# LayerNorm and projections in one stage, with rows turned by DMA and the first weights asked for in quarters

## The edit

The stage of its own for LayerNorm goes away. One stage does both: rows are taken in 8 blocks of 512 and LayerNorm of block n+1 runs on VectorE and ScalarE between the evictions of block n, in group 0 alone. A normalised tile of 128 x 2048 is turned by a DMA from SBUF to SBUF on SyncE's queue, and the turned block is stored in DRAM for groups 1 to 3. Each core's x is rolled so that its own rows are the first two blocks; they are normalised once. K and Q are computed with the weights as the stationary operand, so they come out turned, with real and imaginary halves in tiles of their own (R and I); RoPE works on 128 x 512. All eight PSUM banks form one ring. V is evicted by ScalarE instead of VectorE. K and Q are stored by the queue of GpSimd, which also loads the weights. The first V and K weights are asked for in four quarters each, with a semaphore each.

```diff
     inp("x", [S, D])
-    inp("xq", [QR, D])
...
+    inp("cosT", [128, S])
+    inp("sinT", [128, S])
...
+    scratch("s_xT", [S // 512, 128, NHC * 512])
+    scratch("s_k", [H // 2, 2, 128, S])
+    scratch("s_q", [H // 2, 2, 128, QR])
...
-def phase_layernorm1(nc, stack, d, const):
...
+def phase_project(nc, stack, d, const):
...
+    NBK = S // 512
+    NG = H // 4
+    NX = 4
+    xin = [sb(f"xin{i}", D, F32) for i in range(NX)]
+    ln = [sb(f"lnsb{i}", D) for i in range(3)]
+    xT = [sb(f"xT{i}", NHC * 512) for i in range(2)]
+    w = [sb(f"wslot{i}", NHC * 512) for i in range(4)]
+    cosF, sinF = ([sb(f"{n}{i}", 512, F32) for i in range(2)] for n in ("cosF", "sinF"))
+    rc, rs, ic, is_ = (sb(n, 512, F32) for n in ("rcos", "rsin", "icos", "isin"))
+    KQ = [[sb(f"KQ{i}{n}", 512) for n in "RI"] for i in range(2)]
+    V = [sb(f"Vb{i}", 2048) for i in range(2)]
+    psP = [sc.enter_context(nc.psum_tensor(f"psP{i}", [128, 512], F32)) for i in range(8)]
+    stat = const["stat"]
...
+    SLOT = {"k": (0, 3, 1, 2), "v": (1, 2, 0, 3), "q": (2, 0, 3, 1)}
+    def tiles_of(blk):
+        first = ["v0", "v1", "v2", "v3", "k0R", "k0I", "k1R", "k1I"]
+        later = ["k0R", "k0I", "v0", "v1", "k1R", "k1I", "v2", "v3"]
+        own_rows = ["q0R", "q0I", "q1R", "q1I"] if blk < 2 else []
+        return first, later, own_rows
+    tiles = []
+    for g in range(NG):
+        for blk in range(NBK):
+            first, later, own_rows = tiles_of(blk)
+            for kind in (first if g == 0 else later) + own_rows:
+                tiles.append((g, blk, kind))
...
+    pairs = [t_ for t_ in range(NTL) if tiles[t_][2][-1] == "R"]
...
+    def load_weight(p, g, kind):
+        src = d["w" + kind + "T"].rearrange("(hc p) d -> p hc d", p=128)
+        p.dma_start(out=w[SLOT[kind][g]][:, :].rearrange("p (hc c) -> p hc c", c=512),
+                    in_=src[:, :, g * 512:(g + 1) * 512]).then_inc(w_in[SLOT[kind][g]], 16)
...
     with nc.Block() as block:
+        @block.gpsimd
+        def _(p):
+            for kind in "vk":
+                for piece in range(4):
+                    src = d["w" + kind + "T"].rearrange("(hc p) d -> p hc d", p=128)
+                    p.dma_start(
+                        out=w[SLOT[kind][0]][:, piece * 2048:(piece + 1) * 2048].rearrange("p (hc c) -> p hc c", c=512),
+                        in_=src[:, 4 * piece:4 * piece + 4, 0:512]).then_inc(piece_in[kind][piece], 16)
+            load_weight(p, 0, "q")
+            load_weight(p, 1, "k")
+            pair = 0
+            for g in range(NG):
+                for blk in range(NBK):
+                    n = NBK * g + blk
+                    if g == 0:
+                        for t4 in range(4):
+                            p.wait_ge(turned[t4], 16 * (blk + 1))
+                        p.dma_start(out=d["s_xT"][blk], in_=xT[n % 2][:, :]).then_inc(xT_out[n % 2], 16)
+                    if g + 1 < NG and blk == 2:
+                        p.wait_ge(projected, last_of_kind[g, "q"] + 1)
+                        load_weight(p, g + 1, "v")
+                    while pair < len(pairs) and tiles[pairs[pair]][:2] == (g, blk):
+                        kind = tiles[pairs[pair]][2]
+                        p.wait_ge(roped, 2 * pair + 2)
+                        dst = d["s_k" if kind[0] == "k" else "s_q"][2 * g + int(kind[1])]
+                        for c in range(2):
+                            p.dma_start(out=dst[c, :, blk * 512:(blk + 1) * 512],
+                                        in_=KQ[pair % 2][c][:, :]).then_inc(kq_out[pair % 2], 16)
+                        pair += 1
+                if g + 1 < NG:
+                    p.wait_ge(projected, last_of_block[g, NBK - 1] + 1)
+                    load_weight(p, g + 1, "q")
+                    if g + 2 < NG:
+                        load_weight(p, g + 2, "k")
+            for i in range(2):
+                p.wait_ge(kq_out[i], 32 * len(range(i, len(pairs), 2)))
         @block.sync
         def _(sp):
...
+            def load_x(i):
+                if i >= NX:
+                    sp.wait_ge(applied, i - NX + 1)
+                sp.dma_start(out=xin[i % NX][:, :], in_=d["x"][i * 128:(i + 1) * 128, :]).then_inc(x_in[i % NX], 16)
+            def load_tables(n):
+                blk = n % NBK
+                if n >= 2:
+                    sp.wait_ge(mults, 2 * len([t_ for t_ in pairs if t_ <= last_of_block[divmod(n - 2, NBK)]]))
+                for tab, name in ((cosF, "cosT"), (sinF, "sinT")):
+                    sp.dma_start(out=tab[n % 2][:, :],
+                                 in_=d[name][:, blk * 512:(blk + 1) * 512]).then_inc(tab_in[n % 2], 16)
+            for i in range(NX):
+                load_x(i)
+            load_tables(0)
+            load_tables(1)
+            for i in range(NT):
+                blk, t4 = divmod(i, 4)
+                sp.wait_ge(applied, i + 1)
+                if blk >= 2 and t4 == 0:
+                    sp.wait_ge(projected, last_of_block[0, blk - 2] + 1)
+                    sp.wait_ge(xT_out[blk % 2], 16 * (blk // 2))
+                sp.dma_start_transpose(
+                    out=xT[blk % 2][:, :].rearrange("p (c q) -> p c q", q=512)[:, :, t4 * 128:(t4 + 1) * 128],
+                    in_=ln[i % 3][:, :]).then_inc(turned[t4], 16)
+                if i + NX < NT:
+                    load_x(i + NX)
+                if t4 == 3 and blk >= 2:
+                    load_tables(blk)
+            for n in range(NBK, NBK * NG):
+                blk = n % NBK
+                sp.wait_ge(projected, last_of_block[divmod(n - 2, NBK)] + 1)
+                sp.wait_ge(xT_out[n % 2], 16 * (NBK // 2))
+                sp.dma_start(out=xT[n % 2][:, :], in_=d["s_xT"][blk]).then_inc(xT_in[n % 2], 16)
+                load_tables(n)
+        @block.tensor
+        def _(t):
+            for t_, (g, blk, kind) in enumerate(tiles):
+                n = NBK * g + blk
+                W = w[SLOT[kind[0]][g]]
+                X = xT[n % 2]
+                if t_ == first_of_kind[g, kind[0]] and (g or kind[0] == "q"):
+                    t.wait_ge(w_in[SLOT[kind[0]][g]], 16 * weight_count(g, kind[0]))
+                if g:
+                    if kind == "k0R":
+                        t.wait_ge(xT_in[n % 2], 16 * ((n - NBK) // 2 + 1))
+                elif kind[0] == "v":
+                    t.wait_ge(turned[int(kind[1])], 16 * (blk + 1))
+                if t_ >= 8:
+                    if t_ - 8 in v_index:
+                        t.wait_ge(v_copied, v_index[t_ - 8] + 1)
+                    else:
+                        t.wait_ge(mults, half_index[t_ - 8] + 1)
+                for hc in range(NHC):
+                    if t_ == first_of_kind[g, kind[0]] and g == 0 and kind[0] != "q" and hc % 4 == 0:
+                        t.wait_ge(piece_in[kind[0]][hc // 4], 16)
+                    if kind[0] == "v":
+                        q0 = hc * 512 + int(kind[1]) * 128
+                        m = t.matmul(psP[t_ % 8][:, :], X[:, q0:q0 + 128], W[:, hc * 512:(hc + 1) * 512],
+                                     start=(hc == 0), stop=(hc == NHC - 1))
+                    else:
+                        c0 = hc * 512 + int(kind[1]) * 256 + (128 if kind[2] == "I" else 0)
+                        m = t.matmul(psP[t_ % 8][:, :], W[:, c0:c0 + 128], X[:, hc * 512:(hc + 1) * 512],
+                                     start=(hc == 0), stop=(hc == NHC - 1))
+                m.then_inc(projected, 1)
...
+            def sums(i):
+                v.wait_ge(x_in[i % NX], 16 * (i // NX + 1))
+                if i >= 4:
+                    v.wait_ge(applied, i - 3)
+                v.reduce_sum(col(i, 0), xin[i % NX][:, :], axis=AX.X).then_inc(summed, 1)
...
+            def rope(pair):
+                t_ = pairs[pair]
+                g, blk, kind = tiles[t_]
+                n = NBK * g + blk
+                if pair == 0 or tiles[pairs[pair - 1]][:2] != (g, blk):
+                    v.wait_ge(tab_in[n % 2], 32 * (n // 2 + 1))
+                R, I = psP[t_ % 8], psP[(t_ + 1) % 8]
+                v.wait_ge(projected, t_ + 1)
+                if pair:
+                    v.wait_ge(roped, 2 * pair)
+                v.tensor_tensor(rc[:, :], R[:, :], cosF[n % 2][:, :], ALU.mult).then_inc(own_m, 1)
+                v.tensor_tensor(rs[:, :], R[:, :], sinF[n % 2][:, :], ALU.mult).then_inc(mults, 1)
+                v.wait_ge(projected, t_ + 2)
+                v.tensor_tensor(ic[:, :], I[:, :], cosF[n % 2][:, :], ALU.mult).then_inc(own_m, 1)
+                v.tensor_tensor(is_[:, :], I[:, :], sinF[n % 2][:, :], ALU.mult).then_inc(mults, 1)
+                if pair >= 2:
+                    v.wait_ge(kq_out[pair % 2], 32 * (pair // 2))
...
+                v.tensor_tensor(KQ[pair % 2][1][:, :], ic[:, :], rs[:, :], ALU.add).then_inc(roped, 1)
...
+                v.tensor_tensor(KQ[pair % 2][0][:, :], rc[:, :], is_[:, :], ALU.subtract).then_inc(roped, 1)
+            for i in range(4):
```

(216 more changed lines are left out.)

109 lines of the change are left out of this document (24 added, 85 removed).

## The program it belongs to

```python
x = x + attn(layernorm(x), wq, wk, wv, wo)   # 16 heads of 128, RoPE on q and k, softmax over 4096 keys
x = x + ffn(layernorm(x))                    # gate and up to 8192, silu(gate) * up, 2 of 4 kept, down
def _rope_apply(x, cos, sin):                # pairs (2z, 2z+1) of each head
    out_r = xr * c - xi * sn
    out_i = xr * sn + xi * c
```

## The kernel as it stood

| what | value |
|---|---|
| median of 3 runs | 3823.07 us (3821.94 to 4275.72) |
| the profiled execution's own time | 3829.9 us |
| span of the slowest core in it | 3828.2 us (cores 3795.8 to 3828.2) |
| TensorE matmul busy | 3288.4 us (86%) |
| VectorE busy | 1264.2 us (33%) |
| ScalarE busy | 873.1 us (23%) |
| granted TensorE clock, mean | 0.973 |

### Profiler output for the unedited kernel

One profiled execution on the slowest core, in us unless ns is written; L12 is line 12 of the kernel. 1 busy time (PEld: TensorE's weight loads), 2 busy tenths in 40 slices (PEclk: granted clock), 3 DMA queues, 4 the chain that ended last, 5 costly groups with the idle time before them and its releaser, 6 DMA issues. The chain is left out here.

```text
span 3828.2 us, 43600 instructions; the slowest of 8 cores (3795.8 to 3828.2 us)
## 1 busy us (share of the span) xinstructions
PE 3288.4 (86%) x15443; PEld 1485.3 (39%) x15744; DVE 1264.2 (33%) x2563; ACT 873.1 (23%) x964; POOL 66.0 (2%) x113
## 2 busy tenths in 40 slices
PE   2324998998999996999999976399999999999999
PEld 1222443444444442333333322144444444444444
DVE  6651443443444440111111122124345345420000
ACT  6650000000000004666666631111111111100000
POOL 0000000000000000000000000000000000000000
PEclk9999999999999997999999988699999999999999
DMA  8759347347343338111111012444444444445553
GB/s 258 239 178 177 108 114 170 109 120 167 112 129 121 107 122 187 50 50 50 50 50 50 1 63 85 115 90 77 77 78 77 78 77 77 78 88 120 119 118 84
DMA packets 174577, 403.97 MB, mean 106 GB/s; under 512 B 33056, under 2 KB 112928, under 8 KB 151840
## 3 DMA queue, kind: packets, MB, share of 16 engines
q0 software_dynamic: 40656, 134.22, 20.3%
q1 hardware_dynamic: 63440, 199.81, 16.7%
q10 hardware_dynamic: 70272, 67.14, 5.2%
HBM read 455.64 MB, written 79.69 MB: 140 GB/s over the span
## 5 line engine op out<-in xcount | busy, mean ns | idle before, releaser
L480 ACT ACTIVATE expT<-psS 128x1024 bf16<-128x1024 f32 x512 | 520.4, 1023 | 238.0 <-PE psS L445 238.0
L286 PE MATMUL psK<-wk_sb,p2lnT 128*128 128x512 bf16 x1992 | 460.6, 382 | 73.1 <-DMA p2lnT<-s_ln1T 69.7
L700 PE MATMUL ps<-l,w 128*128 128x512 bf16 x2007 | 461.6, 380 | 39.9 <-DMA l<-s_ln2T 37.8
L295 PE MATMUL psV<-wv_sb,p2lnT 128*128 128x512 bf16 x2012 | 461.0, 379 | 1.9
L707 PE MATMUL ps<-l,w 128*128 128x512 bf16 x2007 | 459.9, 379 | 2.2
L725 PE MATMUL ps<-w,hT 128*128 128x512 bf16 x2007 | 440.0, 379 | 2.2
L461 PE MATMUL psSum<-expT,ones 128*128 128x512 bf16 x1004 | 300.2, 378 | 52.0 <-ACT expT L480 44.3
L445 PE MATMUL psS<-Qp,Kp 128*128 128x512 bf16 x1002 | 296.3, 381 | 37.4 <-DMA Qp<-s_qT 36.2
L490 DVE RECIPROCAL rs<-psSum 128x512 f32<-128x512 f32 x32 | 107.4, 3357 | 668.3 <-PE psSum L461 668.3
L700 PEld LDWEIGHTS ps<-l,w 128*128 128x128 bf16 x2048 | 200.5, 98 | 281.0 <-issue 40.7
L286 PEld LDWEIGHTS psK<-wk_sb,p2lnT 128*128 128x128 bf16 x2048 | 196.0, 98 | 286.6 <-issue 76.9
(11 more groups left out here) (82 smaller groups left out, 2109.7 us busy)
## 6 DMA issues: line engine op xcount, KB each, us to landing
p2lnT<-s_ln1T SPq DMA_DIRECT2D x128, 512.0 KB, 3.8
w<-wgu POOLq DMA_DIRECT2D x64, 1024.0 KB, 8.3
xin<-x SPq DMA_DIRECT2D x32, 1024.0 KB, 6.0
w<-wdc POOLq DMA_DIRECT2D x32, 1024.0 KB, 8.4
s_ln1T<-lnT ACTq DMA_DIRECT2D x32, 512.0 KB, 6.8
s_v<-V_sb ACTq DMA_DIRECT2D x256, 64.0 KB, 2.9
s_kT<-kT_st ACTq DMA_DIRECT2D x128, 128.0 KB, 2.8
p2lnT<-s_qln SPq DMA_DIRECT2D x32, 512.0 KB, 4.2
```

The costliest lines, as they stand in the source:

```text
L286: m = t.matmul(psK[n % 2][:, :], lnT[n % 2][:, hc * 128:(hc + 1) * 128], w[:, hc * 512:(hc + 1) * 512], start=(hc == 0), stop=(hc == NHC - 1))
L295: m = t.matmul(psV[n % 2][:, :], lnT[n % 2][:, hc * 128:(hc + 1) * 128], wv[g % 2][:, hc * 512:(hc + 1) * 512], start=(hc == 0), stop=(hc ...
L480: a.activation(out=expT[n % 4][:, :], in_=psS[n % 2][:, :], func=AF.Exp, scale=float(ESC)).then_inc(exped, 1)
L700: m = t.matmul(ps[2 * (n % 4)][:, :], w[it % NW][:, hc * 128:(hc + 1) * 128], l2[:, hc * QR + r * 512:hc * QR + (r + 1) * 512], start=(hc ...
```

## On the chip

Change in run time: -6.2%.

The kernel went from 3824.7 us to 3591.1 us (medians; 3589.6 to 4154.7 in four runs of the changed kernel). The ratio is 0.9385 with a 95% interval of 0.9366 to 0.9403: 234 us less, where 275 were forecast. The profiled execution has a span of 3588.5 us on its slowest core. Ratios and times of runs here are those of undisturbed executions; the top of the range is a disturbed one.

What follows compares the result with a forecast made beforehand. Bound twice over: no projection until 331.5 us, then TensorE nearly without a break. 35 + 345 + 775 + 36 = 1191 us to attention instead of 1469, some 275 less: 3555 us, range 3470 to 3680.

Steps and rivals of the forecast that it cites:

- 994 us for 288 tiles: Whole projection: 4 groups of 72 tiles at 3.45 us each need 994 us, before and after the change.
- 0.22 us for each of 640 turned blocks: Projection before: turning K and Q on TensorE, about 0.22 us for each of 640 blocks, goes away.
- 35 us to the first matmul: Start of the new stage: first x, one LayerNorm, one turn by DMA and a quarter of the weights take 35 us.
- 345 us for the first group of 512 columns: Group 0, with LayerNorm under it: 345 us allowed, against 248 us at TensorE's pace.
- 775 us for the other three groups: Groups 1 to 3 of the projection: 3 x 248 us plus 30 for weights and clock.
- the 30 us allowed there for weights and clock: Groups 1 to 3: 30 us on top of 3 x 248 us.
- 36 us ahead of attention: Between projection and attention: the wait of 36 us for the first K and Q stays.
- 90 MB at 310 GB/s: Group 0's DMA traffic: some 90 MB at about 310 GB/s at most, 290 us at the least.
- an allowance of 55 us: Group 0 above its 290 us: K and Q stores queue behind weights, and a block's last LayerNorm waits for RoPE.
- The chain that the prediction did name: Group 0: a block's last LayerNorm waits for that block's RoPE, then needs 2.1 us for the application and its turn.
- The rival: Group 0: if each of 32 turns takes over 20 us, about 770 us and kernel 3970 us; chance of slower 0.08.

## Looking back

### Why the prediction was right, and which terms of its sum were off

The prediction was that taking LayerNorm out of its own stage shortens the part ahead of attention by some 275 us, to 3555 us (3470 to 3680). Measured were 3591 us, 234 less: right way, inside the range, 36 us above the forecast.

**The main cause.** LayerNorm no longer stands in front of the projection; it runs under it. With the overlap alone undone, all else of the change kept, the kernel took 3752 to 3757 us instead of 3591; by the ratios to the kernel before, measured beside each (0.9795 and 0.9385), the overlap is worth about 157 us of the 234. Between the profiles the first matmul of attention came 242.7 us earlier on the slowest core, and the steps add up: the overlap gives 168.5 (1394.4 us without it, 1225.9 with it), the projection by itself 104.8 (1100.8 us before, 996.0 in the run without overlap), and 30.2 us are given back, since 32 tiles normalised and turned by DMA hold up the first matmul longer when they stand alone (361.7 us) than 40 tiles turned on TensorE did (331.5); the wait ahead of attention takes 0.4. On the median of the eight cores attention starts at 1453.8 us before, 1373.7 without the overlap and 1212.6 with it: 161 us for the overlap and 80 for the rest, with some 10 given back there instead of 30 (first matmul at 334.8 and 324.8).

**The second cause, a shorter projection.** The prediction set 994 us for 288 tiles; alone they took 996.0. Of the 104.8 us the turning of K and Q on TensorE is about 37: the old kernel without it took 37 us less (0.9904 of its time). What else it lost is read from its trace and was not tried: waits of TensorE for rows, 42 us behind the first load, and matmuls at a lower clock after such waits (granted 0.98 from 500 to 1400 us, where the projection alone had 1.00). The prediction did not name these waits. In the run without overlap, with the turned rows read in blocks of 512 (2 MB a load) and K and Q that come out turned, TensorE had none. The prediction's 0.22 us for each of 640 turned blocks was a misreading; that is the time of four (0.23 us). It did not enter the sum, which went from one attention start to the other.

**Term by term.** 35 us to the first matmul were 41.9. 345 us for the first group of 512 columns, under which LayerNorm runs, were 397.6 (41.9 to 439.5): this is the step that failed. 775 us for the other three groups were 748, so the 30 us allowed there for weights and clock were not needed. 36 us ahead of attention were 38. In sum 1226 instead of 1191. That the sum missed by only 35 us is in part luck: the 27 us too many in the later groups hid half of the 53 missing in the first.

**Why the first group took longer.** The argument was: 90 MB at 310 GB/s, 290 us at the least, the rest an allowance of 55 us. The bytes were right, 93.8 MB in 440 us. The rate was worked out from a stage without turns by DMA (243 GB/s at a DMA share of 0.78), and did not carry over: from 200 to 400 us the DMA engines were full, at shares of 1.12 and 1.14, with 232 and 209 GB/s. The turns fill them without any projection too: with the overlap undone the shares were 1.02 and 1.11 from 100 to 300 us, at 238 and 196 GB/s. With the turn left out, the first group ended at 377.0 us instead of 439.5, and the kernel took 3534 us: the turns cost about 60 us (57 by the times, 62 by the ratios). With a plain copy of the same tiles in pieces of 256 B in their place it took 3578 to 3594 us, so about 43 us come with moving the tile once more and about 19 with the turning (0 to 37 by the intervals). Whether the 43 are the small pieces or the extra move wasn't separated.

Packet size alone isn't what made 310 GB/s into 232. With the turns 68,416 of 89,492 packets were under 512 B, without them 2,192 of 28,776; but with the plain copy it was 67,980 of 89,842, and from 200 to 300 us its engines moved 264 GB/s at a share of 0.97. Divided by their shares, as the prediction did, the rates from 200 to 300 us are an estimated 317 GB/s without the move (238 at 0.75), 272 with the copy and 207 with the turn, against 312 in the stage before. What the Trainium skill says in "DMA: Bandwidth & Descriptors", section "Specifications", bears on this: transfers should have at least 512 B to run at line rate. The trace agrees only in part, in that the copy in small packets has a lower rate than 312; most of the loss with the turns is not explained by it.

Of the 149 us by which the first group exceeds 72 tiles of 3.45 us, waits for turned rows are 97.6 (139.5 less the first 41.9) and waits for banks that ScalarE had yet to empty 15.1. Nearly all of the other 36 are matmuls at the low clock: in 17 places behind a wait the matmuls took longer than as many do elsewhere, some 33 us together. A run of 16 matmuls took 5.0 to 6.1 us there instead of 3.6. The granted clock was 1.00, the level of 2.4 GHz, in the long stretches of the later groups, a mean of 0.85 from 300 to 400 us, and 0.59, near the level of 1.2 GHz, in the 6 us from 77.9 us on, behind a wait of 13.4 us. The prediction had no term for this. The Trainium skill, in "TensorE: Matmul & The Clock Gate", Part 1, has the clock fall to 1.2 GHz when TensorE idles; here it fell after waits of 3 to 13 us for a turn, and the trace agrees.

**The chain that the prediction did name.** It said that the last LayerNorm of a block waits for that block's RoPE, then for the application and the turn. The timeline of the changed kernel shows another chain for the last tile of the sixth block (SyncE's turns, VectorE's last RoPE step, ScalarE's square and application, the V tile that waits for its turn):

```profile
286.71 18.63 SPq L198 DMA_TRANSPOSE xT<-lnsb  x1
...
313.08 0.69 DVE L293 TENSOR_TENSOR KQ1R<-rcos,isin 128x512 bf16<-128x512 f32 x1
...
313.71 1.91 ACT L322 ACTIVATE lnsb<-xin 128x2048 bf16<-128x2048 f32 x1 [3.65 <-DMA xT<-lnsb]
...
317.33 8.03 SPq L198 DMA_TRANSPOSE xT<-lnsb  x1
...
317.83 2.09 ACT L329 ACTIVATE lnsb<-xin,stat 128x2048 bf16<-128x2048 f32 x1 [0.88 <-DVE stat L270]
...
326.06 7.64 SPq L198 DMA_TRANSPOSE xT<-lnsb  x1
...
336.00 5.00 PE L235 MATMUL psP<-wslot,xT 128*128 128x512 bf16 x16 [2.90 <-DMA xT<-lnsb]
```

RoPE ends at 313.8, but the tile's square had waited until 313.7 for a buffer of the turn issued at 286.7, which landed after 26.9 us. The application ends at 319.9; the tile's turn is issued only at 326.1, since SyncE's queue is busy with the turn ahead of it (8.0 us) until then, and lands 9.7 us later. So here it is the turns, their three buffers and their one queue that hold the tile up, and not RoPE. The issue of one turn took 1.4 to 18.6 us of that queue, 6.3 at the median, and x is loaded through it too. What more buffers, a second queue for x or another place for RoPE would bring wasn't tried.

**The rival.** It was that turns of over 20 us each would make the first group about 770 us long (32 x 20 is 640; 770 would take 24 each) and the kernel slower. Ten of the 32 turns did take over 20 us from issue to landing; the median of all was 9.3. Four of the ten are those of the first block (21.6 to 29.2 us), while weights that were not yet wanted shared the engines: with the first Q and the second K weights asked for after the first block, the third and fourth turn landed after 9.4 and 7.2 us (the first two still took 21 to 22), and the fourth V tile started at 63.4 us instead of 88.8. Little of it stayed: the kernel took 3583 us, about 14 less by the ratios, whose intervals overlap. Five more are the first turns of the last five blocks, each issued within 2 us of the 2 MB store of the block before it.

**The quarters.** With the first V and K weights asked for whole the kernel took 3594 us (ratio 0.9377 against 0.9385): no difference. The first tile was released by its turn in both.

### What to carry to other kernels

A stage that keeps TensorE idle is worth hiding under the next one, but price the overlap by the resource that both will share: here the DMA engines, which LayerNorm with its turns filled even by itself. Take the rate for such a budget from a stage that does the same kind of transfer: 310 GB/s, worked out from plain loads and stores, became 209 to 232 with turns among them. Look also at what stands in one queue and how many buffers wait for it. Splitting a load into pieces brought nothing here, where the first tile waited for something else.

### What the runs showed of the hardware

A turn of 128 x 2048 in bfloat16 by DMA from SBUF to SBUF goes out as packets under 512 B, about 2,070 of them (68,416 less 2,192, over 32), and takes, by the time of its packets, at least 3.8 us of all 16 engines for 512 KB. A plain copy in pieces of 256 B takes at least 2.3 (51.2 - 34.2 = 17.0% of 440 us, over 32). The plain store of such a tile to DRAM in the kernel before took 1.3 (a share of 18.3% of 280 us, over 40 stores). From issue to landing a turn took 4.3 us at best and 32.5 at worst. The issue of a turn held SyncE's queue for up to 18.6 us, that of the plain copy for 0.6 to 0.7, but there the x loads in the same queue took up to 20.0 us to issue (9.2 with the turns).
